# A fused scan and expert layer on one core: the router's VectorE work is placed in other slots

## The chip, the cores and the metric

The kernel runs on one core of one Trainium2 chip. The metric is the time of one execution on the device in microseconds (us). A core has TensorE (PE in the rows), VectorE (DVE), ScalarE (ACT), GpSimd (POOL) and SyncE (SP); here SyncE only issues transfers. The engines run in step through semaphores alone, and each of them takes its instructions strictly in the order in which they are written.

## The reference

```python
xn = layernorm(x)                                  # x: (2, 2048, 128)
# branch 1: a recurrence over time with 16 states per channel
dt = soft_clamp(softplus(xn @ Wdt.T + bdt), 0.001, 0.1, 0.5)
B, C = xn @ WB.T, xn @ WC.T
dA = exp(soft_clamp(dt[..., None] * A, -8, 8, 0.5))
h = dA_t * h + dt_t * B_t * x_t;  h *= min(20 / |h|, 1);  y_t = h @ C_t + Dp * x_t
# branch 2: 64 experts in 8 groups of 8, a shared expert, and a router
scores = sigmoid(xn @ router_w.T);  sfc = scores + correction_bias
# group score = sum of the two best of a group; the best 4 groups stay;
# the best 8 experts of these are picked; weights = scores / sum * 2.5
routed = sum_e combine[:, e] * (relu(xn @ up_w[e])**2 @ down_w[e])
shared = relu(xn @ shared_up_w)**2 @ shared_down_w
return x + y + routed + shared
```

## The kernel before, in words

The 4096 tokens are worked in 8 **chunks** of 512 (`CT`, `NCH`). A chunk has 34 **slots** (`SLOTS`): 2 for the shared expert and 32 for pairs of experts. Every engine has its own program, written out slot by slot; nothing reorders it, so the slot numbers in the code are the order of the work.

- In slot s TensorE makes the up product of slot s into one of two PSUM banks `U` (lines 1122 to 1124, three matmuls in split precision) and the down product of slot s-3 into `DN` (line 1172). The up product of s waits until the relu of s-2 has read its bank (`wait_read`).
- VectorE's slot s begins with the relu of slot s-1 times the gate (`mul`, line 880). In odd slots it runs the scan of state n over time (line 949), in even slots it multiplies a state by C (`ymul`, line 892). State n is scanned in slot 2n+1 and multiplied in slot 2n+2.
- ScalarE squares the relu (line 727, `square`) and makes the decay factors of a state ahead (lines 697 and 703).
- GpSimd multiplies the B rows of a state by dt*x two states ahead (line 531, `inject`) and adds the products of the states up into `yacc` (line 540): state n in slot 2n+2.
- SyncE issues the transfers in one order (`transfers`): for every state the rows of B and C (`rows`, into a ring of 6), for every two pairs the gate rows (`gates_in`, into a ring of 4), and at certain states x of a later chunk (`x_next`), the x for the result (`x_result`), and the stores of `rest` and of the result (`store_rest`, `store_result`). An issue that waits holds all issues behind it.

Beside the 34 slots every engine prepares the chunk ahead in the same loop (`prep(c + 1, slot)`, in chunks 0 to 6): statistics of x (VectorE, lines 810 and 814), the norm's factors (GpSimd), `xn` (ScalarE), its transposition and products (TensorE), and then the **router**. The router is a chain: `sfc` (VectorE), 32 maxima over groups of eight into `g8` (line 830), the group scores `g1a`, their maxima `gtop`, `g1b` and `g1c` (lines 838 to 851); `masked` on GpSimd (lines 469 and 472); `top8` and `picked` on VectorE (lines 857 to 867); `masked` again as the picked scores on GpSimd (line 486), their sum `wsum` (VectorE, line 870), the weights `cc` (GpSimd, lines 491 to 501), and in slot 27 TensorE's transposition of `cc` (line 1163), which the next chunk's gates come from. The projection for dt is called z (TensorE), then `zt`, `wexp`, `soft` (ScalarE).

One result of the chunk before is finished inside a chunk: `norms` (a maximum over the products of norm), `rest_sum`, and `result`, which adds x to the transposed sum in `res`, which `store_result` stores.

Of the kernel before, what the change touches and what calls it, by code (L numbers as in the profile page):

```python
# [29 lines left out]
ALU = mybir.AluOpType  # L30
# [3 lines left out]
P = 128  # L34
# [14 lines left out]
def layer_program(nc, x_in, wdt_in, bdt_in, wb_in, wc_in, alog_in, dp_in, rw_in, cbias_in,  # L49
# [20 lines left out]
    LAG = 3  # L70
    ABUFS = 4
# [25 lines left out]
    with ExitStack() as ctx:  # L97
# [46 lines left out]
        relu, act = sb("relu", [P, 2, CT]), sb("act", [P, ABUFS, CT])  # L144
# [113 lines left out]

        def state_bank(c, n):

            return DC[(c * N + n) % 3][:, :]
# [10 lines left out]
        DVE_PREP = 10  # L272
        TAKEN = -3.0e38
        POOL_PREP = 12
# [31 lines left out]
        def _(sp):  # L306
# [66 lines left out]
            def transfers(c, first, last):  # L373
                if first:
                    for n in range(BUFS):
                        rows(c, n)
                    for i in range(SBUFS):
                        gates_in(c, i)
                    for n in range(BUFS, N):
                        rows(c, n)  # L380
                        gates_in(c, n - BUFS + SBUFS)
                    for i in range(N - BUFS + SBUFS, N):
                        gates_in(c, i)
                    return
# [12 lines left out]
                gates_in(c, N - 2)  # L397
                gates_in(c, N - 1)
# [28 lines left out]
        def _(pool):  # L427
# [15 lines left out]
            def prep(pc, slot):  # L443
# [155 lines left out]
        def _(act_e):  # L599
# [37 lines left out]
            def prep(pc, slot):  # L637
                if slot == 2:
# [4 lines left out]
                if slot == 4:  # L643
# [3 lines left out]
                if slot == 7:  # L647
# [3 lines left out]
                if slot == 9:  # L651
# [9 lines left out]
                if slot == 8:  # L661
                    store_bc(pc)
# [60 lines left out]
            def square(c, slot):  # L723
                s = c * SLOTS + slot
                act_e.wait_ge(gated_done, s + 1)
                wait(act_e, down_done, s - ABUFS + 1)
                a.activation(act_at(c, slot), relu[:, slot % 2, :], ACT.Square).then_inc(sq_done, 1)  # L727
# [68 lines left out]
        def _(dve):  # L796
# [3 lines left out]
            def prep(pc, slot):  # L800
# [15 lines left out]
                if slot == 5:  # L816
# [23 lines left out]
                if slot == 16.5:  # L840
# [8 lines left out]
                if slot == 17.5:  # L849
                    ch.wait()  # L850
                    v.tensor_scalar(g1c[:, :], g1b[:, :], TAKEN, None, ALU.is_equal).then_inc(groups_ready, 1)
                if slot in (19.5, 20):
                    if slot == 19.5:
                        dve.wait_ge(masked_ready, pc)
                        alone(dve)
                    for k in range(KB // 2) if slot == 19.5 else range(KB // 2, KB):
# [15 lines left out]
            def mul(c, slot):  # L872
# [5 lines left out]
                wait(dve, sq_done, c * SLOTS + slot - 1)  # L878
                if pair >= 0:
                    v.scalar_tensor_tensor(out=relu[:, slot % 2, :], in0=U[slot % 2][:, :], scalar=0.0,  # L880
                                           in1=gate_rows[:, k // 2 % SBUFS, slot % 2, :],
                                           op0=ALU.max, op1=ALU.mult).then_inc(gated_done, 1)
                else:
                    v.tensor_scalar(relu[:, slot % 2, :], U[slot % 2][:, :], 0.0, None, ALU.max).then_inc(gated_done, 1)
# [29 lines left out]
            def chunk(c, first, last):  # L914
                if not last:
                    chains["v"] = Chain(dve, dve_prep, c * DVE_PREP)
                for slot in range(SLOTS):
# [11 lines left out]
                    if slot == 5 and not first:  # L929
                        norms(c - 1)  # L930
                    if not last:
                        prep(c + 1, slot - 0.5)
                    if slot == 20 and not first:
# [19 lines left out]
                assert last or chains["v"].n == DVE_PREP, chains["v"].n  # L953
# [164 lines left out]
        def _(pe):  # L1118
# [18 lines left out]
            def prep(pc, slot):  # L1137
                if slot == 4:
# [4 lines left out]
                if slot == 6:  # L1143
# [4 lines left out]
                if slot == 8:  # L1148
# [4 lines left out]
                if slot == 10:  # L1153
# [35 lines left out]
            def chunk(c, first, last):  # L1189
                for slot in range(SLOTS):  # L1190
# [19 lines left out]
                    if slot > 2 * NB + 2 and slot % (2 * NB) == 4:  # L1210
                        norms(c, slot // (2 * NB) - 1)
# [70 lines left out]
```

## Time and profile before

| what | number |
|---|---|
| runs of the kernel before | 539.44 us median of 3 (538.43 to 540.37) |
| the profiled execution's own time | 539.7 us |
| its span in the profile | 537.9 us |
| TensorE, VectorE, ScalarE, GpSimd busy | 91%, 89%, 85%, 80% of the span |
| mean granted TensorE clock | 0.981 of full speed |
| transfers | 149.31 MB, 278 GB/s on the mean |

The span is what the profile covers of the execution; 1.8 us lie around it. All four engines are busy for most of the time, so the table alone does not say which of them the others wait for.

### The profile page before, as it was taken

To read this page: it belongs to the slowest core of one execution; us is meant where nothing else is said; L and a number is where in the kernel's file an instruction comes from. 1 tells how busy PE (TensorE), PEld (TensorE's weight loads), DVE (VectorE), ACT (ScalarE), POOL (GpSimd) and SP (SyncE) were. 2 spreads that over 40 slices of the span, in tenths; PEclk is the share of its full clock that TensorE was granted. 3 is DMA by queue.
4 is the path that set the end of the run, shared out by engine and by line. 5 is a ranking of instruction groups with operands and counts; after the bars stand their busy time and mean duration, and the time that the engine had idled before them with its cause. 6 is when DMAs were issued, how large, how long until landed. Compare 5 with 4: busy or idle time off the path is not lost.

```text
span 537.9 us, 7842 instructions
## 1 busy us (share of the span) xinstructions
PE 491.0 (91%) x1668; PEld 276.0 (51%) x1668; DVE 481.0 (89%) x1142; ACT 455.4 (85%) x897; POOL 432.2 (80%) x408
## 2 busy tenths in 40 slices
PE   2359989999999998999899999999989998999996
PEld 1236545554455645565455544556455654555552
DVE  3748989999989999999999999899998999989995
ACT  3877898898989898898898989898988989879872
POOL 3679989786998879887897879988798878968760
PEclk9859999999999999999999999999999999999999
DMA  8978866998689977898769986899768987699951
GB/s 198 301 279 242 314 240 226 337 322 295 212 251 379 331 252 213 324 340 290 263 225 331 328 303 201 272 363 331 250 204 309 360 300 256 208 348 311 361 192 40
DMA packets 65648, 149.31 MB, mean 278 GB/s; under 512 B 14048, under 2 KB 31040, under 8 KB 65600
## 3 DMA queue, kind: packets, MB, share of 16 engines
q1 hardware_dynamic: 63728, 147.07, 80.1%
q10 hardware_dynamic: 1872, 1.75, 1.0%
q14 instruction: 35, 0.29, 0.2%
q8 instruction: 13, 0.21, 0.2%
HBM read 143.03 MB, written 5.77 MB: 277 GB/s over the span
## 4 chain that ended last, share of the span: by engine, by line
PE 53%; DVE 15%; issue 14%; POOL 12%; DMA 2%; ACT 2%; DVEq 0%; ACTq 0%; POOLq 0%; SPq 0%
PE DN L1172 25%; PE U L1122 8%; PE U L1123 7%; PE U L1124 7%; DVE DC L949 3%; DVE g L830 3%; DVE relu L880 3%; DVE bc_rows L892 2%; POOL yacc L540 2%; POOL bc_rows L531 2%; POOL wroot L499 1%; PE GR L1179 1%; PE M L1128 1%; PE M L1163 1%; POOL cc L491 1%
## 5 line engine op out<-in xcount | busy, mean ns | idle before, releaser
L1172 PE MATMUL DN<-act,down 128*128 128x512 f32 x512 | 261.8, 593 | 1.8 <-ACT act L727 1.8
L540 POOL TENSOR_TENSOR yacc<-yacc,bc_rows 128x512 f32<-128x512 f32 x120 | 154.5, 1287 | 65.1 <-DVE bc_rows L892 64.2
L727 ACT ACTIVATE act<-relu 128x512 f32<-128x512 f32 x272 | 169.5, 623 | 43.3 <-DVE relu L880 37.7
L880 DVE SCALAR_TENSOR_TENSOR relu<-U,gate_rows 128x512 f32<-128x512 f32 x256 | 174.7, 682 | 29.1 <-PE U L1124 13.4
L1122 PE MATMUL U<-x_hi,up_hi 128*128 128x512 f32 x256 | 166.6, 651 | 16.7 <-DVE relu L880 16.5
L531 POOL TENSOR_TENSOR bc_rows<-dtx_all,bc_rows 128x512 f32<-128x512 f32 x128 | 164.3, 1286 | 1.8 <-DMA bc_rows<-bc_dram 1.1
L949 DVE TENSOR_TENSOR_SCAN DC<-DC,carry,bc_rows 128x512 f32<-128x512 f32 x96 | 122.9, 1280 | 0.0
L1172 PEld LDWEIGHTS DN<-act,down 128*128 128x128 f32 x512 | 95.2, 188 | 28.3 <-ACT act L727 6.3
L1123 PE MATMUL U<-x_lo,up_hi 128*128 128x512 f32 x256 | 101.8, 398 | 0.0
L1124 PE MATMUL U<-x_hi,up_lo 128*128 128x512 f32 x256 | 101.6, 397 | 0.0
L697 ACT ACTIVATE DC<-dt_all,a 128x512 f32<-128x512 f32 x128 | 88.5, 691 | 13.0 <-DVE bc_rows L892 4.2
L1122 PEld LDWEIGHTS U<-x_hi,up_hi 128*128 128x128 f32 x256 | 48.6, 190 | 96.1 <-DVE relu L880 62.4
L892 DVE TENSOR_TENSOR bc_rows<-DC,bc_rows 128x512 f32<-128x512 f32 x120 | 81.5, 679 | 0.0
L703 ACT ACTIVATE DC<-DC 128x512 f32<-128x512 f32 x128 | 74.6, 583 | 0.7 <-issue 0.3
L719 ACT ACTIVATE hsq<-DC 128x512 bf16<-128x512 f32 x128 | 74.2, 580 | 0.0
L1123 PEld LDWEIGHTS U<-x_lo,up_hi 128*128 128x128 f32 x256 | 49.1, 192 | 31.4 <-issue 29.6
L1124 PEld LDWEIGHTS U<-x_hi,up_lo 128*128 128x128 f32 x256 | 48.6, 190 | 12.2
L949 DVE TENSOR_TENSOR_SCAN DC<-DC,bc_rows 128x512 f32<-128x512 f32 x32 | 39.0, 1220 | 2.6 <-ACT DC L703 2.6
L1172 PE MATMUL DN<-act,sdown 128*128 128x512 f32 x32 | 18.3, 657 | 3.0 <-ACT act L727 3.0
L830 DVE MAX8 g<-sfc 128x8 f32<-128x8 f32 x224 | 17.0, 151 | 0.0
L1179 PEld LDWEIGHTS GR<-hsq,ones_bf 128*32 128x32 bf16 x128 | 3.3, 92 | 24.3 <-issue 23.5
L721 ACT ACTIVATE carry<-DC 128x1 f32<-128x1 f32 x96 | 15.6, 162 | 0.0
(157 smaller groups left out, 439.2 us busy)
## 6 DMA issues: line engine op xcount, KB each, us to landing
bc_rows<-bc_dram SPq DMA_DIRECT2D x128, 512.0 KB, 5.7
gate_rows<-gate_dram SPq DMA_DIRECT2D x128, 512.0 KB, 5.5
xs<-in_L_attn_x SPq DMA_DIRECT2D x8, 256.0 KB, 4.8
down<-in_L_ffn_down_w SPq DMA_DIRECT2D x8, 256.0 KB, 5.1
xr<-in_L_attn_x SPq DMA_DIRECT2D x8, 256.0 KB, 9.0
rest_kept_dram<-rest SPq DMA_DIRECT2D x8, 256.0 KB, 6.1
out<-res SPq DMA_DIRECT2D x8, 256.0 KB, 4.4
dtx_all<-in_L_ffn_up_w SPq DMA_DIRECT2D x3, 512.0 KB, 5.5
```

The costliest lines, as they stand in the source:

```text
L531: g.tensor_tensor(b, dtx_all[:, sl(c)], b, ALU.mult).then_inc(dbp_done, 1)
L540: g.tensor_tensor(yacc[:, c % 2, :], yacc[:, c % 2, :], c_rows[:, (c * N + n) % BUFS, :], ALU.add).then_inc(yacc_done, 1)
L697: a.activation(state_bank(c, n), dt_all[:, sl(c)], ACT.Tanh, scale=a16[:, n:n + 1]).then_inc(tanh_done, 1)
L703: a.activation(state_bank(c, n), state_bank(c, n), ACT.Exp, scale=16.0).then_inc(exp_done, 1)
L727: a.activation(act_at(c, slot), relu[:, slot % 2, :], ACT.Square).then_inc(sq_done, 1)
L880: v.scalar_tensor_tensor(out=relu[:, slot % 2, :], in0=U[slot % 2][:, :], scalar=0.0, in1=gate_rows[:, k // 2 % SBUFS, slot % 2, :], op0=A ...
L892: v.tensor_tensor(dst, state_bank(c, n), c_rows[:, (c * N + n) % BUFS, :], ALU.mult).then_inc(ym_done, 1)
L949: v.tensor_tensor_scan(state_bank(c, n), state_bank(c, n), b_rows[:, (c * N + n) % BUFS, :], initial, ALU.mult, ALU.add).then_inc(scan_don ...
L1122: mm(dst, hi, x_hi[:, cols], start=start, stop=False)
L1123: mm(dst, hi, x_lo[:, cols], start=False, stop=False)
L1124: return mm(dst, lo, x_hi[:, cols], start=False, stop=stop)
L1172: mm(DN[:, :], w, act_at(c, slot), start=slot == 0, stop=slot == SLOTS - 1).then_inc(down_done, 1)
```

## The change

The router's VectorE steps and the steps that feed them move to other slots. `relu` has three buffers in place of two, so the relu of slot s waits for the square of s-3 and no longer of s-2. `xn`, its transposition, the logits and the tanh come one slot earlier; z and its first two ScalarE steps come two slots later. The statistics of x for the chunk after the next are made in slot 30 of a chunk and no longer at its begin, and so x is asked for at state 9 of the chunk ahead. GpSimd's first `masked` moves from slot 18 to 17. `norms` moves from slot 5 to 7, `result` from slot 20 to 24, and the first group of norm products on TensorE from slot 12 to 14.

```diff
-        relu, act = sb("relu", [P, 2, CT]), sb("act", [P, ABUFS, CT])
+        relu, act = sb("relu", [P, RBUFS, CT]), sb("act", [P, ABUFS, CT])
+        NORM_SLOTS = (14, 20, 28)
...
                         gates_in(c, n - BUFS + SBUFS)
+                        if n == 9:
+                            x_next(c + 1)
...
-                    if n == 0 and not last:
-                        x_next(c)
+                    if n == 9 and c < NCH - 2:
+                        x_next(c + 1)
...
-                if slot == 12:
+                if slot == 11:
                     pool.wait_ge(sig_tanh, pc + 1)
...
-                if slot == 18:
+                if slot == 17:
                     pool.wait_ge(groups_ready, pc)
...
-                if slot == 11:
+                if slot == 13:
                     act_e.wait_ge(z_done, pc + 1)
...
-                if slot == 13:
+                if slot == 15:
                     act_e.wait_ge(z_copied, pc + 1)
...
-                if slot in (13, 13.5, 14, 14.5):
-                    k = int(2 * (slot - 13))
+                if slot in (10, 11, 12, 13):
+                    k = slot - 10
...
-                if slot == 15.5:
+                if slot == 13.5:
                     op(v.tensor_tensor, g1a[:, :], g8[:, :, 0], g8[:, :, 1], ALU.add)
-                if slot == 16:
+                if slot == 14:
...
-                if slot == 17:
+                if slot in (15, 16):
                     ch.wait(True)
-                    for k in range(KB):
+                    for k in range(KB // 2) if slot == 15 else range(KB // 2, KB):
...
-                if slot == 17.5:
+                if slot == 16.5:
...
-                if slot in (19.5, 20):
-                    if slot == 19.5:
+                if slot in (18.5, 19.5):
+                    if slot == 18.5:
...
-                wait(dve, sq_done, c * SLOTS + slot - 1)
+                wait(dve, sq_done, c * SLOTS + slot + 1 - RBUFS)
...
-                    if slot == 5 and not first:
+                    if slot == 7 and not first:
                         norms(c - 1)
...
+                    if slot == 30 and c < NCH - 2:
+                        assert chains["v"].n == DVE_PREP, chains["v"].n
+                        chains["v"] = Chain(dve, dve_prep, (c + 1) * DVE_PREP)
+                        prep(c + 2, -0.5)
-                    if slot == 20 and not first:
+                    if slot == 24 and not first:
                         result(c - 1)
...
-                if slot == 10:
+                if slot == 12:
                     pe.wait_ge(sig_tanh, pc + 1)
...
-                    if slot > 2 * NB + 2 and slot % (2 * NB) == 4:
-                        norms(c, slot // (2 * NB) - 1)
+                    if slot in NORM_SLOTS:
+                        norms(c, NORM_SLOTS.index(slot))
```

The following rows are instructions in program order: line, operation, what it writes and reads, shape. First VectorE in slots 14 to 18 of a middle chunk before (`relu` opens a slot, `DC<-` is a scan, `bc_rows<-DC` a `ymul`):

```order
L830 MAX g<-sfc 128x8 x8
L949 SCALAR_TENSOR_TENSOR DC<-DC,carry,bc_rows 128x512
L880 SCALAR_TENSOR_TENSOR relu<-U,gate_rows 128x512
L892 TENSOR_TENSOR bc_rows<-DC,bc_rows 128x512
L805 TENSOR_TENSOR g1a<-g 128x32
L838 MAX gtop<-g1a 128x8 x4
L880 SCALAR_TENSOR_TENSOR relu<-U,gate_rows 128x512
L805 MEMSET gtop 128x4x4
L949 SCALAR_TENSOR_TENSOR DC<-DC,carry,bc_rows 128x512
L846 MATCH_REPLACE g1b<-gtop,g1a 128x8 x4
```

And VectorE now, from the end of slot 13 to slot 16:

```order
L837 MAX g<-sfc 128x8 x8
L887 SCALAR_TENSOR_TENSOR relu<-U,gate_rows 128x512
L899 TENSOR_TENSOR bc_rows<-DC,bc_rows 128x512
L812 TENSOR_TENSOR g1a<-g 128x32
L845 MAX gtop<-g1a 128x8 x4
L887 SCALAR_TENSOR_TENSOR relu<-U,gate_rows 128x512
L812 MEMSET gtop 128x4x4
L960 SCALAR_TENSOR_TENSOR DC<-DC,carry,bc_rows 128x512
L853 MATCH_REPLACE g1b<-gtop,g1a 128x8 x2
L887 SCALAR_TENSOR_TENSOR relu<-U,gate_rows 128x512
L899 TENSOR_TENSOR bc_rows<-DC,bc_rows 128x512
L853 MATCH_REPLACE g1b<-gtop,g1a 128x8 x2
```

The group scores, their maxima and half of the matches stand ahead of the `ymul` of slot 16 now; before they stood behind it.

GpSimd in slots 17 to 19 before (`yacc` is the adding up, `bc_rows<-dtx_all` an `inject`):

```order
L531 TENSOR_TENSOR bc_rows<-dtx_all,bc_rows 128x512
L540 TENSOR_TENSOR yacc<-yacc,bc_rows 128x512
L469 TENSOR_TENSOR masked<-sfc,g1c 128x256
L472 TENSOR_SCALAR masked<-masked 128x256
L531 TENSOR_TENSOR bc_rows<-dtx_all,bc_rows 128x512
L476 TENSOR_TENSOR root<-inv,sig 128x256
```

And GpSimd now, in the same place:

```order
L538 TENSOR_TENSOR bc_rows<-dtx_all,bc_rows 128x512
L476 TENSOR_TENSOR masked<-sfc,g1c 128x256
L479 TENSOR_SCALAR masked<-masked 128x256
L547 TENSOR_TENSOR yacc<-yacc,bc_rows 128x512
L538 TENSOR_TENSOR bc_rows<-dtx_all,bc_rows 128x512
L483 TENSOR_TENSOR root<-inv,sig 128x256
```

The two `masked` instructions stand ahead of the `yacc` of state 8 now and no longer behind it.

VectorE around `res` before, in slot 20, between the two halves of `top8`:

```order
L892 TENSOR_TENSOR bc_rows<-DC,bc_rows 128x512
L857 MAX top<-masked 128x8 x2
L909 TENSOR_TENSOR res<-M,xr 128x512
L857 MAX top<-masked 128x8 x2
L880 SCALAR_TENSOR_TENSOR relu<-U,gate_rows 128x512
```

And now, in slots 23 and 24, behind `wsum`:

```order
L960 SCALAR_TENSOR_TENSOR DC<-DC,carry,bc_rows 128x512
L877 TENSOR_REDUCE wsum<-masked 128x4
L887 SCALAR_TENSOR_TENSOR relu<-U,gate_rows 128x512
L899 TENSOR_TENSOR bc_rows<-DC,bc_rows 128x512
L916 TENSOR_TENSOR res<-M,xr 128x512
L887 SCALAR_TENSOR_TENSOR relu<-U,gate_rows 128x512
```

`res` comes four slots later. On SyncE's queue the store of `res` keeps its place, which is at state 15, ahead of that state's rows and of the last three loads of gate rows of the chunk.

## Rows read from the trace of the kernel before

**Rows 1.** The page's first part: busy us, share of the span, instructions.
```profile
PE 491.0 (91%) x1668; PEld 276.0 (51%) x1668; DVE 481.0 (89%) x1142; ACT 455.4 (85%) x897; POOL 432.2 (80%) x408
```

**Rows 2.** Waits of the engines: us in total, times, longest.
```profile
POOL yacc L540 <- DVE bc_rows L892: 64.2, 46, 3.9
...
PE U L1122 <- DVE relu L880: 16.5, 28, 2.7
...
DVE wsum L870 <- POOL masked L486: 3.1, 6, 0.9
```

**Rows 3.** Timeline of TensorE: first and last transposition of `cc` of seven.
```profile
85.63 0.62 PE L1163 MATMUL M<-ident,cc 128*64 128x128 f32 x4 [0.16 <-POOL cc L501]
...
462.46 0.63 PE L1163 MATMUL M<-ident,cc 128*64 128x128 f32 x4 [0.17 <-POOL cc L501]
```

**Rows 4.** Timeline of GpSimd in chunk 2: start, us, instruction, idle before.
```profile
189.91 1.27 POOL L540 TENSOR_TENSOR yacc<-yacc,bc_rows 128x512 f32<-128x512 f32 x1 [2.08 <-DVE bc_rows L892]
...
194.08 1.27 POOL L540 TENSOR_TENSOR yacc<-yacc,bc_rows 128x512 f32<-128x512 f32 x1 [1.65 <-DVE bc_rows L892]
195.31 0.63 POOL L469 TENSOR_TENSOR masked<-sfc,g1c 128x256 f32<-128x256 f32 x1
...
196.97 1.28 POOL L531 TENSOR_TENSOR bc_rows<-dtx_all,bc_rows 128x512 f32<-128x512 f32 x1
198.19 0.75 POOL L476 TENSOR_TENSOR root<-inv,sig 128x256 f32<-128x256 f32 x1
...
210.75 0.61 POOL L501 TENSOR_TENSOR cc<-cc,wroot 128x256 f32<-128x256 f32 x1 [0.18 <-POOL wroot L499]
```

**Rows 5.** Timeline of VectorE in chunk 2, to slot 0 of chunk 3.
```profile
180.02 0.69 DVE L880 SCALAR_TENSOR_TENSOR relu<-U,gate_rows 128x512 f32<-128x512 f32 x1 [0.31 <-PE U L1124]
...
181.63 0.69 DVE L880 SCALAR_TENSOR_TENSOR relu<-U,gate_rows 128x512 f32<-128x512 f32 x1 [0.33 <-issue]
...
189.76 0.21 DVE L805 TENSOR_TENSOR g1a<-g 128x32 f32<-128x32 f32 x1
...
190.40 0.67 DVE L880 SCALAR_TENSOR_TENSOR relu<-U,gate_rows 128x512 f32<-128x512 f32 x1
...
192.19 0.07 DVE L846 MATCH_VALUE_LOAD g1b<-gtop,g1a 128x8 f32 x1
...
192.72 0.68 DVE L880 SCALAR_TENSOR_TENSOR relu<-U,gate_rows 128x512 f32<-128x512 f32 x1
...
194.72 0.69 DVE L880 SCALAR_TENSOR_TENSOR relu<-U,gate_rows 128x512 f32<-128x512 f32 x1 [0.63 <-ACT act L727]
...
206.76 0.68 DVE L880 SCALAR_TENSOR_TENSOR relu<-U,gate_rows 128x512 f32<-128x512 f32 x1
...
212.84 0.69 DVE L880 SCALAR_TENSOR_TENSOR relu<-U,gate_rows 128x512 f32<-128x512 f32 x1
...
221.17 0.69 DVE L880 SCALAR_TENSOR_TENSOR relu<-U,gate_rows 128x512 f32<-128x512 f32 x1 [0.87 <-PE U L1124]
221.78 0.86 DVE L810 BATCH_NORM_STATS2 stats<-xs 128x6 f32<-128x128 f32 x4
```

**Rows 6.** Timeline of ScalarE in chunk 2: `wexp`, and the last step of `inv`.
```profile
183.43 0.63 ACT L660 ACTIVATE wexp<-zt 128x512 f32<-128x512 f32 x1
...
195.01 0.43 ACT L671 ACTIVATE inv<-inv 128x256 f32<-128x256 f32 x1
```

**Rows 7.** Waits of SyncE's queue: us in total, times, longest.
```profile
SPq L252 <- DVE res L909: 23.1, 8, 17.0
```

**Rows 8.** Timeline of SyncE's queue in chunk 2: the store and the rows behind it.
```profile
198.90 0.39 SPq L342 DMA_DIRECT2D out<-res  x1
201.17 0.32 SPq L357 DMA_DIRECT2D bc_rows<-bc_dram  x1
```

**Rows 9.** Gate rows' transfers from 160 to 250 us.
```profile
DMA to landing us min/median/max: 3.8/5.9/8.8
```

**Rows 10.** The load of gate rows issued at 157.94, third of three 0.6 us apart.
```profile
gate_rows<-gate_dram SPq DMA_DIRECT2D x1, 512.0 KB, 6.2
```

More of the change, by code:

```diff
@@ L70, in layer_program @@
     LAG = 3
+    RBUFS = 3
     ABUFS = 4
@@ L257, in act_at, with relu_at @@
             return act[:, (c * SLOTS + slot) % ABUFS, :]
+        def relu_at(c, slot):
+            return relu[:, (c * SLOTS + slot) % RBUFS, :]
         def state_bank(c, n):
@@ L271, in layer_program @@
         LEAD = 2
-        DVE_PREP = 10
+        DVE_PREP = 11
         TAKEN = -3.0e38
+        NORM_SLOTS = (14, 20, 28)
         POOL_PREP = 12
@@ L637, in prep @@
             def prep(pc, slot):
-                if slot == 2:
+                if slot == 1:
                     act_e.wait_ge(rstd_ready, pc + 1)
@@ L642, in prep @@
                     i.then_inc(xn_ready, 1)
-                if slot == 4:
+                if slot == 3:
                     act_e.wait_ge(xt_done, pc + 1)
@@ L646, in prep @@
                     a.activation(x_hi[:, par(pc)], M[:, :], ACT.Copy).then_inc(xhi_ready, 1)
-                if slot == 7:
+                if slot == 6:
                     act_e.wait_ge(lg_done, pc + 1)
@@ L650, in prep @@
                     a.activation(bc_all[:, :], M[0:E + 2 * N, :], ACT.Copy).then_inc(bc_ready, 1)
-                if slot == 9:
+                if slot == 8:
                     act_e.wait_ge(lgt_done, pc + 1)
@@ L654, in prep @@
                                  scale=0.5).then_inc(sig_tanh, 1)
-                if slot == 11:
+                if slot == 13:
                     act_e.wait_ge(z_done, pc + 1)
                     a.activation(zt[:, :], M[:, :], ACT.Relu, scale=-1.0, bias=zbias[:, 0:1]).then_inc(z_copied, 1)
-                if slot == 13:
+                if slot == 15:
                     act_e.wait_ge(z_copied, pc + 1)
                     a.activation(wexp[:, :], zt[:, :], ACT.Exp, scale=-1.0, bias=Z_TOP).then_inc(act_prep, 1)
-                if slot == 8:
+                if slot == 7:
                     store_bc(pc)
@@ L726, in square @@
                 wait(act_e, down_done, s - ABUFS + 1)
-                a.activation(act_at(c, slot), relu[:, slot % 2, :], ACT.Square).then_inc(sq_done, 1)
+                a.activation(act_at(c, slot), relu_at(c, slot), ACT.Square).then_inc(sq_done, 1)
             def split_up(q):
@@ L815, in prep @@
                     i.then_inc(var_ready, 1)
-                if slot == 5:
+                if slot == 4:
                     dve.wait_ge(xhi_ready, pc + 1)
@@ L819, in prep @@
                                     ALU.subtract).then_inc(xlo_ready, 1)
-                if slot == 10:
+                if slot == 9:
                     dve.wait_ge(sig_tanh, pc + 1)
@@ L839, in prep @@
                     ch.then(i)
-                if slot == 16.5:
+                if slot == 14.5:
                     op(v.memset, gtop[:, :, TOPG:], 3.0e38)
-                if slot == 17:
+                if slot in (15, 16):
                     ch.wait(True)
-                    for k in range(KB):
+                    for k in range(KB // 2) if slot == 15 else range(KB // 2, KB):
                         groups = slice(k * G, (k + 1) * G)
@@ L848, in prep @@
                     ch.then(i)
-                if slot == 17.5:
+                if slot == 16.5:
                     ch.wait()
                     v.tensor_scalar(g1c[:, :], g1b[:, :], TAKEN, None, ALU.is_equal).then_inc(groups_ready, 1)
-                if slot in (19.5, 20):
-                    if slot == 19.5:
+                if slot in (18.5, 19.5):
+                    if slot == 18.5:
                         dve.wait_ge(masked_ready, pc)
                         alone(dve)
-                    for k in range(KB // 2) if slot == 19.5 else range(KB // 2, KB):
+                    for k in range(KB // 2) if slot == 18.5 else range(KB // 2, KB):
                         i = v.max(top8[:, k, :], masked[:, k, :])
@@ L877, in mul @@
                 dve.wait_ge(up_done, c * SLOTS + slot + 1)
-                wait(dve, sq_done, c * SLOTS + slot - 1)
+                wait(dve, sq_done, c * SLOTS + slot + 1 - RBUFS)
                 if pair >= 0:
-                    v.scalar_tensor_tensor(out=relu[:, slot % 2, :], in0=U[slot % 2][:, :], scalar=0.0,
+                    v.scalar_tensor_tensor(out=relu_at(c, slot), in0=U[slot % 2][:, :], scalar=0.0,
                                            in1=gate_rows[:, k // 2 % SBUFS, slot % 2, :],
@@ L883, in mul @@
                 else:
-                    v.tensor_scalar(relu[:, slot % 2, :], U[slot % 2][:, :], 0.0, None, ALU.max).then_inc(gated_done, 1)
+                    v.tensor_scalar(relu_at(c, slot), U[slot % 2][:, :], 0.0, None, ALU.max).then_inc(gated_done, 1)
             def ymul(c, n):
@@ L914, in chunk @@
             def chunk(c, first, last):
-                if not last:
+                if first:
                     chains["v"] = Chain(dve, dve_prep, c * DVE_PREP)
@@ L928, in chunk @@
                         ymul(c, n - 1)
-                    if slot == 5 and not first:
+                    if slot == 7 and not first:
                         norms(c - 1)
-                    if not last:
+                    if not last and (slot or first):
                         prep(c + 1, slot - 0.5)
-                    if slot == 20 and not first:
+                    if slot == 30 and c < NCH - 2:
[3 more added lines that the diff above has]
+                    if slot == 24 and not first:
                         result(c - 1)
@@ L1137, in prep @@
             def prep(pc, slot):
-                if slot == 4:
+                if slot == 3:
                     pe.wait_ge(xn_ready, pc + 1)
@@ L1142, in prep @@
                     transposes(lambda k: xn[:, k, :]).then_inc(xt_done, 1)
-                if slot == 6:
+                if slot == 5:
                     pe.wait_ge(xlo_ready, pc + 1)
@@ L1147, in prep @@
                     three(M[0:E + 2 * N, :], proj_hi[:, 1, 0:E + 2 * N], proj_lo[:, 1, 0:E + 2 * N], par(pc)).then_inc(lg_done, 1)
-                if slot == 8:
+                if slot == 7:
                     pe.wait_ge(bc_ready, pc + 1)
@@ L1152, in prep @@
                     i.then_inc(lgt_done, 1)
-                if slot == 10:
+                if slot == 12:
                     pe.wait_ge(sig_tanh, pc + 1)
```

1 line of the change is left out of this document (removed).

## The prediction

> **What bounds the kernel now.** I read the busy shares first: TensorE 491.0, VectorE 481.0, ScalarE 455.4 and GpSimd 432.2 us of 537.9 [rows 1]. No engine is the bound by itself, so the waits come next. TensorE's up products wait 16.5 us for VectorE's relu in 28 cases, and GpSimd's adding up of states waits 64.2 us for VectorE's products [rows 2]. So VectorE is late somewhere. The timelines of one chunk say where. TensorE transposes `cc` at 85.63 us for the first and at 462.46 us for the last of seven times [rows 3], so a chunk takes 62.8 us, and everything below repeats 7 times at most, once for each chunk that prepares another. The last chunk has no router and is left as it is.
>
> In chunk 2 VectorE still waits for TensorE at slots 12 and 13 (0.31 and 0.33 us before the relus at 180.02 and 181.63); behind the relu of slot 13 stand the 32 maxima, and from there to the relu in slot 29 it has one large gap, 0.63 us for ScalarE's square at 194.72 [rows 5]. GpSimd is the other half. It waits 1.65 us for the product of state 8, starts `yacc` at 194.08, then does `masked` from 195.31 to 196.97, and goes on to `cc`, which ends at 210.75 + 0.61 = 211.36 [rows 4]. Nothing in that piece waits by more than some tenths, and TensorE's transposition waits for it, 0.16 us in the first and 0.17 us in the last chunk that has one [rows 3]. So the stretch from slot 16 to slot 27 is set by GpSimd: `yacc` of state 7 at 189.91, 21.45 us until `cc`, of which 1.65 us are a wait and 19.8 us work.
>
> **What the change does to that stretch.** `masked` takes 1.66 us (195.31 to 196.97) and now stands ahead of the `yacc` for which GpSimd waited 1.65 us [rows 4]. `g1c`, which it needs, is made in slot 17, while GpSimd is still busy with `inject` of state 10. The wait is filled: **-1.65 us a chunk**. This is the bound from above for this stretch, since 19.8 us of work stay.
>
> It is not all kept. Ahead of the product of state 7 (slot 16), VectorE now also does `g1a` and `gtop` (189.76 to 190.40, 0.64 us) and half of the matches (half of 192.19 to 192.72, 0.27 us), 0.91 us more than before [rows 5]. Of that 0.64 us can be paid by the gaps at 180.02 and 181.63, since the maxima now begin in slot 10, ahead of them [rows 5]. So the product of state 7 comes 0.27 us (all gaps used) to 0.91 us later (none); I take 0.45, nearer to the first because the maxima now stand in front of both gaps: **+0.45**. And behind the picked scores' sum VectorE now has `res` as well, which was paid for in slot 20. VectorE waited for those scores in six chunks, 3.1 us in all [rows 2], and GpSimd's instructions up to them are as many as before, so that wait stays or grows, and what is moved behind it comes on top of VectorE's run to slot 27. I give that 0.1 us, between 0 (GpSimd still comes last) and the 0.68 us that the relu at 192.72 takes for as many columns [rows 5]: **+0.1**. Together -1.1 us a chunk, between -1.65 and -0.05.
>
> **What it does behind that stretch.** On SyncE's queue the store of `res` stands ahead of the rows of state 15 and the last three loads of gate rows. The store waited 23.1 us for `res` in eight cases, 17.0 in the longest, which is the end of the program; the other seven took 6.1 us together, 0.87 each [rows 7]. So already before, SyncE got there before `res`, and issued it at 198.90 [rows 8]. Moving `res` by four slots holds the queue for four more slots, about 7 us (62.8 / 34 = 1.85 us a slot), and behind it stand the rows and the gate load that the relu of slot 28 reads (the relu at 212.84). In place of 2.3 us between the store and the next rows (198.90, 201.17 [rows 8]) these will follow at once: store 0.39, rows 0.32 [rows 8] and two tenths of gaps, so the gate load is issued 0.9 us after `res`. Its landing takes 3.8 to 8.8 us, 5.9 in the middle [rows 9]; third of three issued closely it took 6.2 [rows 10]. VectorE needs from behind `res` to that relu what it needs from the relu at 206.76 to that at 212.84, 6.1 us with a gap of a tenth, so 6.0 [rows 5]. With 5.9 the load is 0.9 + 5.9 - 6.0 = 0.8 us late; the ends are nothing (3.8) and 3.7 us (8.8). I take 0.8, since the middle row and the row of three agree within 0.3.
>
> Is that lateness paid? Before, VectorE had a reserve of 0.87 us behind slot 32 (the relu at 221.17), and the statistics came behind it, 0.86 us and some tenths for their second step [rows 5]. The change puts the statistics into slot 30, ahead of this reserve, which they use up. So the late relu goes on to TensorE whole: **+0.8 us** in each chunk that has both a `res` and a router, chunks 1 to 6. In chunk 0 there is no `res`. In the last there is no router, and VectorE waits for TensorE there, so 0.8 us are hidden.
>
> A rule of the Trainium skill speaks against this part of the change. "DMA: Bandwidth & Descriptors", section "Anatomy of one DMA", says that a semaphore's wait is held on the engine that issues, before dispatch, and that the transfer engines only work off their queues. The trace agrees: the rows at 201.17 stand behind the store at 198.90 in one order of issue [rows 8]. By the rule nothing behind the store can pass it while it waits.
>
> **Edits at nothing.** Three `relu` buffers remove the 0.63 us at 194.72 [rows 5]; VectorE then only reaches the wait for `masked` and for the picked scores earlier, so GpSimd's 19.8 us hide it. If GpSimd were not the last, this would give 0.63 us a chunk. `xn`, the logits and the tanh keep their distances and all move by one slot; z and norm's first group give TensorE the same matmuls two slots later, in slots where VectorE now lags. The statistics are ready before GpSimd asks, whose wait there was not in front of TensorE's work. x is asked for at state 9 and read in slot 30, some 20 slots for a transfer that takes far less than that; it also leaves the queue between the last gate rows and the next chunk's rows. `norms` at slot 7 sits where VectorE has as much room as at slot 5. Each of these can cost a tenth or two.
>
> **Sum.** Chunk 0: -1.1. Chunks 1 to 6: -1.1 + 0.8 = -0.3 each, -1.8. Together -2.9 us, from the profiled execution's 539.7 to 536.8. That execution stands 0.26 us above the median of the runs, so **536.5 us**. Its own range, with a tenth or two either way in each chunk and lateness between 0.4 and 1.1, is 533.5 to 539. Changes under 0.3%, 1.6 us, can't be told from none: the runs before span 1.9 us.
>
> **Rivals.**
> - *The gate rows come in time.* The shortest landing was 3.8 us [rows 9], and SyncE has moved nothing for some 7 us when this one is asked for, so the transfer engines may be empty. Lateness 0 up to a landing of 5.1 us; then 7 x -1.1 = -7.7 us, 531.7. Against it: store and rows are ahead of it in the same burst. The same page, in the same section, gives about 2.0 us plus the bytes at 436 GB/s; for 1.3 MB in a row that is an estimate of 5.0 us from the store's issue, in time by that formula. Chance 0.20.
> - *VectorE's crowding was the bound, not GpSimd.* Then the spread would also return TensorE's 16.5 us of waits for the relu [rows 2] whole, 523 from the profiled execution's 539.7. Against it: GpSimd's unbroken run to 211.36 [rows 4]. Chance 0.06.
> - *ScalarE becomes late.* `zt` and `wexp` move two slots towards the logarithm. `inv` ended at 195.44 [rows 6] and GpSimd took it at 198.19 [rows 4], 2.75 us later. GpSimd comes 1.66 us earlier now, and ScalarE gets two steps like the 0.63 us of `wexp` [rows 6] nearer to that place, so nothing is left if both count whole; if ScalarE is 0.9 us later than that, -1.1 becomes -0.2, and with the late gate rows the sum is 7 x -0.2 + 6 x 0.8 = +3.4; with half of it about nothing, 539.7. Chance 0.15.
> - *Slower: the gate rows come later still.* With a landing of 7.3 us, halfway from the middle to the longest [rows 9], the load is 2.2 us late and chunks 1 to 6 lose 1.1 each: 6 x 1.1 - 1.1 = +5.5, 545. It decides from a landing of 6.4 us on: then the six losses eat the seven gains. For it: 6.2 was measured for the third of three [rows 10]. Chance 0.21.
>
> The forecast keeps 0.38. **Faster** by over 0.3%: four fifths of the forecast's cases, the first two rivals: 0.55. **Within 0.3%**: the rest of the forecast and most of ScalarE's: 0.20. **Slower**: 0.25. The range reaches from below the first rival to halfway into the last: 530.5 to 543.
>
> **What would show it.** Right: GpSimd has no wait of over a microsecond ahead of the `yacc` of state 8, and `masked` stands ahead of it; SyncE's wait for `res` grows from 23 to some 65 us in all; a relu in slot 29 of chunks 1 to 6 that waits for its gate rows by 0.4 to 1.1 us, where none did; TensorE waits in slots 32 and 33. Wrong: a transposition of `cc` that waits no more, with TensorE unbroken before it, would say that GpSimd was not last; no wait for gate rows would make the time 5 us shorter; a `root` that waits for `inv` would say that ScalarE was pushed too far.

## The result and the profile after

The changed kernel takes **547.9 us** (median of 4 runs, 547.2 to 549.07). The kernel before, run beside it, takes 539.48 (4 runs). The ratio is 1.0156, with a 95% interval from 1.014 to 1.0173: slower by 8.4 us where 2.9 us of gain were forecast, and above the forecast's range. The profiled execution's span is 545.4 us at a mean granted clock of 0.98 of full speed, as before, so the clock has no part in it.

The page's busy times after (engine, us, share of the span, instructions):

```profile
PE 497.6 (91%) x1668; PEld 273.2 (50%) x1668; DVE 484.7 (89%) x1142; ACT 455.4 (83%) x897; POOL 430.2 (79%) x408
```

Against [rows 1] no engine has gained a share of the span, while the span grew by 7.5 us. So the waits come next (who waited for whom: us in total, times, longest), first those of the engines and then those of SyncE's queue:

```profile
DVE relu L887 <- DMA gate_rows<-gate_dram: 19.9, 8, 4.1
POOL bc_rows L538 <- DMA bc_rows<-bc_dram: 18.2, 7, 3.5
PE U L1132 <- DVE relu L887: 14.8, 32, 2.2
DVE wsum L877 <- POOL masked L493: 2.9, 6, 0.5
...
SPq L253 <- DVE res L916: 78.4, 8, 18.3
```

The waits of TensorE's matmuls for the relu and of VectorE for `masked` are about as in [rows 2]; TensorE's weight loads wait 88.6 us for the relu in all, where it was 62.4 before. SyncE's wait for `res` rose from 23.1 [rows 7] to 78.4 us, and two waits for transfers came with it. In the kernel before they were small, and the first of them only at the start of the program:

```profile
DVE relu L880 <- DMA gate_rows<-gate_dram: 3.8, 1, 3.8
POOL bc_rows L531 <- DMA bc_rows<-bc_dram: 1.1, 2, 0.9
```

SyncE's queue in chunk 2 (start, us to issue) shows how:

```profile
196.83 0.53 SPq L375 DMA_DIRECT2D gate_rows<-gate_dram  x1
206.18 0.40 SPq L347 DMA_DIRECT2D out<-res  x1
206.70 0.43 SPq L362 DMA_DIRECT2D bc_rows<-bc_dram  x1
207.18 1.83 SPq L375 DMA_DIRECT2D gate_rows<-gate_dram  x3
```

For 8.8 us, from 197.36 to 206.18, nothing is issued; then the store, the rows of state 15 and three gate loads go out within 2.8 us. The first of those three loads (issues from 207.1 to 207.6: size, us to landing) and VectorE at the relu in slot 29 that needs it:

```profile
gate_rows<-gate_dram SPq DMA_DIRECT2D x1, 512.0 KB, 7.2
```

```profile
205.41 0.68 DVE L916 TENSOR_TENSOR res<-M,xr 128x512 f32<-128x512 f32 x1
...
214.40 0.69 DVE L887 SCALAR_TENSOR_TENSOR relu<-U,gate_rows 128x512 f32<-128x512 f32 x1 [2.35 <-DMA gate_rows<-gate_dram]
```

GpSimd did what was forecast. In [rows 4] `masked` stood behind a `yacc` that had waited 1.65 us; now:

```profile
190.37 1.27 POOL L547 TENSOR_TENSOR yacc<-yacc,bc_rows 128x512 f32<-128x512 f32 x1 [1.38 <-DVE bc_rows L899]
...
192.84 0.63 POOL L476 TENSOR_TENSOR masked<-sfc,g1c 128x256 f32<-128x256 f32 x1
193.67 0.86 POOL L479 TENSOR_SCALAR masked<-masked 128x256 f32<-128x256 f32 x1 [0.20 <-POOL masked L476]
194.50 1.27 POOL L547 TENSOR_TENSOR yacc<-yacc,bc_rows 128x512 f32<-128x512 f32 x1
...
209.40 0.61 POOL L508 TENSOR_TENSOR cc<-cc,wroot 128x256 f32<-128x256 f32 x1 [0.18 <-POOL wroot L506]
```

The `yacc` of state 8 at 194.50 waits for nothing, and from 190.37 to the end of `cc` at 210.01 it is 19.64 us. The transpositions of `cc` on TensorE date gain and loss:

```profile
84.67 0.63 PE L1173 MATMUL M<-ident,cc 128*64 128x128 f32 x4 [0.18 <-POOL cc L508]
146.83 0.63 PE L1173 MATMUL M<-ident,cc 128*64 128x128 f32 x4
...
467.27 0.60 PE L1173 MATMUL M<-ident,cc 128*64 128x128 f32 x4
```

In chunk 0, which has no `res`, it comes 0.96 us earlier than in [rows 3]; in chunk 6 it comes 4.81 us later (467.27 against 462.46).

### The profile page after: what moved, and what is told of

Its sections match the earlier page's. It is cut to its first block, busy times and chain, and to the rows that moved or that the text cites. A ratio compares the mean times of both kernels' runs of the same rounds, so it can differ in the third digit from the quotient of the medians.

```text
span 545.4 us, 7849 instructions
## 1 busy us (share of the span) xinstructions
PE 497.6 (91%) x1668; PEld 273.2 (50%) x1668; DVE 484.7 (89%) x1142; ACT 455.4 (83%) x897; POOL 430.2 (79%) x408
## 4 chain that ended last, share of the span: by engine, by line
PE 33%; DVE 22%; issue 14%; POOL 11%; DMA 9%; ACT 9%; SPq 1%; DVEq 0%; ACTq 0%; POOLq 0%
PE DN L1182 16%; DMA gate_rows<-gate_dram 7%; PE U L1132 6%; DVE DC L960 5%; PE U L1134 4%; PE U L1133 4%; DVE relu L887 4%; DVE bc_rows L899 4%; POOL yacc L547 3%; DVE g L837 2%; POOL bc_rows L538 2%; ACT act L734 2%; ACT DC L710 2%; ACT hsq L726 1%; DVE sfc L829 1%
## 5 line engine op out<-in xcount | busy, mean ns | idle before, releaser
L538 POOL TENSOR_TENSOR bc_rows<-dtx_all,bc_rows 128x512 f32<-128x512 f32 x128 | 164.3, 1286 | 18.2 <-DMA bc_rows<-bc_dram 18.2
L1132 PE MATMUL U<-x_hi,up_hi 128*128 128x512 f32 x256 | 155.9, 609 | 15.1 <-DVE relu L887 14.8
L1132 PEld LDWEIGHTS U<-x_hi,up_hi 128*128 128x128 f32 x256 | 48.5, 190 | 114.3 <-DVE relu L887 88.6
L891 DVE TENSOR_SCALAR relu<-U 128x512 f32<-128x512 f32 x16 | 10.9, 682 | 5.6 <-PE U L1134 4.8
```

The lines of the kernel that those rows point to most:

```text
L538: g.tensor_tensor(b, dtx_all[:, sl(c)], b, ALU.mult).then_inc(dbp_done, 1)
L1132: mm(dst, hi, x_hi[:, cols], start=start, stop=False)
```

## The experiments

The theory from the trace: **the store of `res`, held in SyncE's queue, makes the gate rows late, and that is the whole loss.** Rivals: ScalarE, whose z steps moved towards its table loads; the statistics in slot 30; the late rows of the next chunk on GpSimd; VectorE's spread itself. "Before" was run beside each group of kernels (539.2 to 540.0 us).

**1. `result` in slot 20 again, the rest of the change kept.**

```diff
-                    if slot == 24 and not first:
+                    if slot == 20 and not first:
                         result(c - 1)
```

> The changed kernel with one thing put back: `result` in slot 20. Theory A (the later `res` holds SyncE's queue, and the gate rows behind it come 2.4 us late in chunks 1 to 6): the late gate rows go away and the gain of the first chunk, about 1 us, is kept in all seven: 531 to 533 us. Theory B (the router's new places, the statistics in slot 30 or z's new place make the chunks longer): the time stays near the changed kernel's, 544 to 548 us. Transposition of `cc` 62.7 us apart or more by B, 61.7 by A.

Measured: 534.12 us (4 runs, 533.86 to 534.6), ratio 0.9895 [0.9872, 0.9918]. SyncE waits 23.0 us for `res` again, and of the relu's waits for gate rows only the one at the start of the program is left (3.6). One number turns the change from 1.6% slower to 1.0% faster.

**2. Only that move, in the kernel before.**

```diff
-                    if slot == 20 and not first:
+                    if slot == 24 and not first:
                         result(c - 1)
```

> The kernel before with `result` in slot 24 and nothing else changed. Theory A: the gate rows come late here too; VectorE has its reserve of 0.9 us at the chunk's end, since the statistics stand behind it, so chunks 1 to 6 lose 2.4 - 0.9 = 1.5 us or a bit less: 545 to 549 us. Theory B: 538 to 541 us, as before.

Measured: 546.82 us (4 runs, 545.19 to 547.29), ratio 1.0131 [1.0108, 1.0154]. The move costs 7.1 us by itself, and the relu waits for gate rows as in the changed kernel. Without the start's 3.2 us this is 14.7 us of lateness, so about half of it reaches the end here, where the statistics still stand at the chunk's begin:

```profile
DVE relu L880 <- DMA gate_rows<-gate_dram: 17.9, 8, 3.2
```

**3. `result` stays in slot 24, the store is issued behind the chunk's last gate loads.** This leaves the move on VectorE and takes away only the place in the queue.

```diff
-                    if n == 15:
-                        store_result(c - 1)
...
                 gates_in(c, N - 2)
                 gates_in(c, N - 1)
+                store_result(c - 1)
```

> The changed kernel with `result` still in slot 24, but its store issued behind the chunk's last gate rows, so that nothing waits behind it. Theory A (it is the queue): 531 to 534 us, as with `result` in slot 20. Theory C (it is VectorE's 0.6 us in slot 24, behind the wait for the picked scores, that delays TensorE, or x's and the gate rows' traffic): 541 us or more.

Measured: 533.17 us (4 runs, 532.73 to 533.84), ratio 0.9879 [0.9856, 0.9903], 14.7 us below the changed kernel. VectorE's move of `res` costs nothing; the queue was all of it. The transpositions, to set beside those above:

```profile
83.92 0.63 PE L1172 MATMUL M<-ident,cc 128*64 128x128 f32 x4 [0.17 <-POOL cc L507]
146.03 0.62 PE L1172 MATMUL M<-ident,cc 128*64 128x128 f32 x4
...
455.64 0.60 PE L1172 MATMUL M<-ident,cc 128*64 128x128 f32 x4
```

From chunk 0 to chunk 6 the changed kernel needs 382.60 us, this one 371.72. The difference of 10.88 us is the sum of the five waits for gate rows in between (1.62, 2.35, 2.33, 2.33, 2.22: 10.85). Behind that lie two more, in chunks 6 and 7:

```profile
471.14 0.69 DVE L887 SCALAR_TENSOR_TENSOR relu<-U,gate_rows 128x512 f32<-128x512 f32 x1 [2.02 <-DMA gate_rows<-gate_dram]
...
528.15 0.69 DVE L887 SCALAR_TENSOR_TENSOR relu<-U,gate_rows 128x512 f32<-128x512 f32 x1 [2.91 <-DMA gate_rows<-gate_dram]
```

These 4.93 us lengthen the end of the program by about 2.9 (545.4 - 467.27 against 530.9 - 455.64), so some 2 us are hidden there.

**4. The store one load further back only**, behind the load that slot 28 needs. The rows of the next chunk and the last two gate loads are still held.

```diff
                     if n > 1:
                         gates_in(c, n - 2)
+                    if n == 15:
+                        store_result(c - 1)
                 gates_in(c, N - 2)
```

> The changed kernel with `result` in slot 24 and its store issued behind the rows of state 15 and one load of gate rows, ahead of the last two. Theory D (the late gate rows for slot 28 are the whole cost): those are in time now, and the time is that with the store last, 532 to 535 us. Theory E (the queue's later loads count too: the next chunk's first rows, for which GpSimd waits 2.6 us a chunk, and the gate rows of slots 30 to 33): a good part of the 14 us stays, 538 to 545 us.

Measured: 533.31 us (4 runs, 532.85 to 534.43), ratio 0.988 [0.9864, 0.9897], the same as with the store last. The queue is still held, and that is harmless now:

```profile
SPq L253 <- DVE res L916: 48.7, 8, 16.5
```

GpSimd's wait for the rows of the next chunk, 18.2 us in the changed kernel, is 4.7 us here, so this run alone doesn't clear these rows. Experiment 3 does: there the five waits for gate rows make up the whole difference between the two kernels, and nothing is left for the rows.

**5. The last two gate loads held back until the relu of slot 28 is done.** Why did the load take 7 us, where 5.9 was the middle one? This run is for that landing; the loads held back come late themselves, and the next chunk's rows behind them on the queue are held with them.

```diff
+                sp.wait_ge(gated_done, c * SLOTS + 29)
                 gates_in(c, N - 2)
                 gates_in(c, N - 1)
```

> The changed kernel, with the last two gate loads of chunks 1 to 6 held until the relu of slot 28 is done, so that only the store, the rows of state 15 and the first of the three gate loads are issued in one burst. This looks only at that load's landing (7.1 us in the changed kernel, 5.9 was the middle one of before) and at the wait of the relu of slot 28 (2.35 us). If the loads behind it share the transfer engines with it and so delay it, it lands in 5.5 to 6 us and the wait falls to some 1 us. If it is late for what stands ahead of it (store and rows), or for its own time, it stays at 7 us and the wait at 2.2 to 2.4. The time as a whole says nothing on this: the loads held back come late for the relus of slots 30 and 32 by some 5 us a chunk, 560 us or more.

Measured: 559.38 us (one run). The landing of the load in chunk 2, and the relu:

```profile
gate_rows<-gate_dram SPq DMA_DIRECT2D x1, 512.0 KB, 6.4
```

```profile
216.36 0.69 DVE L888 SCALAR_TENSOR_TENSOR relu<-U,gate_rows 128x512 f32<-128x512 f32 x1 [1.56 <-DMA gate_rows<-gate_dram]
```

From the load's issue to the relu that waits for it, the seven chunks take 6.4, 6.4, 5.1, 5.5, 5.3, 6.3 and 5.7 us here (mean 5.8), and 6.5, 7.2, 7.2, 7.1, 7.1, 6.9 and 7.8 in the changed kernel (mean 7.1). The mean falls by 1.3 us, and the lateness from 2.3 to 1.0 us. In chunk 1 it makes no difference (6.4 against 6.5), and the later chunks differ in more than this edit, since the loads held back shift the program; so this one run doesn't show by itself that the loads issued *behind* the one that is waited for delay it. Two things in the other traces speak for it. In the three kernels that issue this burst whole (the changed one, experiments 2 and 10) all 21 first loads landed in 6.5 to 7.8 us, and none of the seven here took more than 6.4. And among the other gate loads of chunks 1 to 7 in all 14 traces, those issued with two transfers of SyncE under way landed in 4.9 us (median of 92) with nothing issued in the next 2.5 us, in 6.2 (79) with two transfers issued there and in 6.8 (27) with three.

**6. Two relu buffers**, on the kernel of experiment 1.

```diff
-    RBUFS = 3
+    RBUFS = 2
```

> The changed kernel with `result` in slot 20 and two `relu` buffers in place of three. The prediction's step (GpSimd's run hides the relu's wait for the square): same time as with three, within 1 us. Rival (VectorE is the last in slots 17 to 27): 0.6 us a chunk longer, +4 us.

Measured: 541.29 us (10 runs, 539.55 to 542.29), ratio 1.0029 [1.0014, 1.0043], 7.2 us above experiment 1. The relu waits for ScalarE's square where it waited 0.63 us before [rows 5], and by more:

```profile
194.49 0.69 DVE L887 SCALAR_TENSOR_TENSOR relu<-U,gate_rows 128x512 f32<-128x512 f32 x1 [1.24 <-ACT act L734]
```

GpSimd waits in turn, at the `yacc` of state 10, for whose product it did not wait in the kernel before:

```profile
202.49 1.27 POOL L547 TENSOR_TENSOR yacc<-yacc,bc_rows 128x512 f32<-128x512 f32 x1 [1.26 <-DVE bc_rows L899]
```

From the `yacc` of state 7 to the end of `cc` it takes 21.04 us in chunk 2, against 19.84 in experiment 1 (188.97 to 208.81) and 21.45 before [rows 4].

**7. Three relu buffers alone, in the kernel before.**

```diff
-        relu, act = sb("relu", [P, 2, CT]), sb("act", [P, ABUFS, CT])
+        relu, act = sb("relu", [P, RBUFS, CT]), sb("act", [P, ABUFS, CT])
...
-                wait(dve, sq_done, c * SLOTS + slot - 1)
+                wait(dve, sq_done, c * SLOTS + slot + 1 - RBUFS)
```

> The kernel before with three `relu` buffers and nothing else changed. Theory G (GpSimd's run from the product of state 7 to `cc` sets slots 16 to 27, as the prediction has it): the wait of 0.6 us a chunk goes elsewhere, 538 to 540 us. Theory V (VectorE's queue is what is late there, and the second buffer held it): 0.6 us a chunk and more, 533 to 536 us.

Measured: 538.54 us (6 runs, 537.73 to 539.24), ratio 0.9979 [0.9962, 0.9995]: a gain of 0.2%, at most 0.4%. GpSimd's `yacc` of state 8 still waits 1.65 us for its product, as in [rows 4]. So neither half gains by itself: the buffers give 0.2%, the spread without them is 0.3% slower (experiment 6), and both together give 1.0%.

**8. GpSimd's first `masked` in slot 18 again**, on the kernel of experiment 3.

```diff
-                if slot == 17:
+                if slot == 18:
                     pool.wait_ge(groups_ready, pc)
```

> The changed kernel with the store issued last (533.2 us), and GpSimd's first `masked` back in slot 18. Theory G: GpSimd has its wait ahead of state 8's `yacc` again and 1.66 us of work behind it, so 0.8 to 1.6 us a chunk are lost: 539 to 544 us. Theory V: the time stays within 1.5 us of 533.2.

Measured: 547.81 us (4 runs, 547.48 to 548.63), ratio 1.0145 [1.0128, 1.0162], 14.6 us above experiment 3. This is more than `masked`'s own 1.66 us, because the maxima that read it stand a slot earlier now and VectorE waits in each of the seven chunks:

```profile
DVE top L863 <- POOL masked L478: 18.2, 7, 2.9
```

**9. The statistics at the chunk's begin again**, on the kernel of experiment 3.

```diff
-                if first:
+                if not last:
                     chains["v"] = Chain(dve, dve_prep, c * DVE_PREP)
...
-                    if not last and (slot or first):
+                    if not last:
                         prep(c + 1, slot - 0.5)
-                    if slot == 30 and c < NCH - 2:
-                        assert chains["v"].n == DVE_PREP, chains["v"].n
-                        chains["v"] = Chain(dve, dve_prep, (c + 1) * DVE_PREP)
-                        prep(c + 2, -0.5)
```

> The changed kernel with the store issued last (533.2 us), and the statistics of x back at the chunk's begin. If the statistics in slot 30 take VectorE's reserve, as the prediction has it, and no gate rows are late there, it makes no difference, within 1.5 us of 533.2. Rival: `xn`, one slot earlier now, waits for the statistics, and this costs 0.5 us or more a chunk, 537 us or more.

Measured: 534.27 us (4 runs, 534.26 to 537.45), ratio 0.9911 [0.9879, 0.9943]. Its interval overlaps that of experiment 3; where nothing is late, the place of the statistics makes no difference that these runs tell.

**10. The same edit on the changed kernel**, where the gate rows are late.

> The changed kernel, with the next chunk's statistics on VectorE back at the chunk's begin in place of slot 30; the store stays where it holds the queue. The gate rows are as late as in the changed kernel (2 us and more in each chunk). By the prediction's step, the statistics in slot 30 use up VectorE's reserve behind slot 32, so that the lateness costs its whole length: with the reserve of 0.87 us back, chunks 1 to 6 should lose 0.8 us less each, 4 to 5 us in all, about 543 from 547.9. If the reserve isn't the reason (in the kernel with the store issued last the same edit made no gain, 534.27 beside 533.17), the time stays within 1.5 us of 547.9.

Measured: 543.37 us (4 runs, 542.29 to 544.43), ratio 1.0081 [1.0059, 1.0103], 4.5 us below the changed kernel. The gate rows are late as before:

```profile
DVE relu L887 <- DMA gate_rows<-gate_dram: 18.1, 8, 3.4
```

Without the wait at the start (3.4 here, 4.1 in the changed kernel) the lateness is 14.7 us here and 15.8 there. The losses against experiments 9 and 3 are 9.1 and 14.7 us. So with the statistics at the begin the loss is 62% of the lateness, with the statistics in slot 30 it is 93%.

The traces show the reserve more closely. In chunks 1 to 5 the late relus wait 10.85 us in all in both kernels. From the relu of slot 27 to that of slot 33 the changed kernel loses 10.1 us of them against experiment 3, and this one 4.5 us against experiment 9. Some 4 us more of this kernel's loss come later, between slot 33 and slot 27 of the next chunk: ScalarE's `xn` waits 9.3 us for GpSimd's norm factors, 5.8 in experiment 9. That fits the late rows on GpSimd (17.0 us of waits here), but no run tells them apart.

**11. ScalarE's square of slot 16 ahead of the second table load**, on the kernel of experiment 3. There TensorE waits for this square in each chunk that prepares another, by 0.7 to 0.9 us; in the kernel before, where `zt` and `wexp` stand two slots earlier, it waited for it by 0.3 us at most. In chunk 2 (start, us, idle before):

```profile
193.02 1.12 PE L1181 MATMUL DN<-act,down 128*128 128x512 f32 x2 [0.73 <-ACT act L733]
```

```diff
+                if slot == 17 and c < NCH - 1:
+                    square(c, slot - 1)
                 if n < N and slot % 2 == 1:
                     decay_exp(*divmod(c * N + n + 1, N))
-                if slot:
+                if slot and not (slot == 17 and c < NCH - 1):
                     square(c, slot - 1)
```

> The kernel with the store issued last (533.17 us, period of a chunk 61.9), and on ScalarE the square of slot 16 now stands ahead of the decay's exp, and so of the second table load, in each chunk that prepares another. In that kernel TensorE's down product waits 0.73 us a chunk (8.5 us in 9) for this square. If TensorE is the one that is late there, 7 x 0.73 = 5.1 us come back: about 528, and that wait is gone. Rival: VectorE, which had next to no gap from slot 10 to slot 27 in that kernel, is the bound there; then the wait moves on to VectorE's relu or to GpSimd's scores and the time stays at 532 to 534. Second rival: the exp comes 0.6 us later, VectorE's scan of state 9 waits for it, and it is slower, 535 or more.

Measured: 533.48 us (4 runs, 531.92 to 534.54), ratio 0.9884 [0.9859, 0.991]: no gain. The down product of slot 16 no longer waits, but the next one does, for the square of slot 17, which now stands behind the table load:

```profile
195.40 1.13 PE L1183 MATMUL DN<-act,down 128*128 128x512 f32 x2 [0.87 <-ACT act L735]
```

The scan of state 9, which stands behind the exp, waits too, by 0.35 us. So the wait only moved one product on, and the run can't tell what the kernel would be worth without it, nor whether VectorE is then the bound. How full the engines are is read in experiment 3, from the transposition of `cc` in chunk 1 to the one in chunk 2 (length, then busy us and instructions of PE, PEld, DVE, ACT, POOL, granted clock, DMA share, GB/s):

```profile
146.03:207.98 61.95, 60.41 (x209) 33.69 (x210) 59.65 (x141) 55.57 (x116) 52.85 (x51) 1.00 0.87 292
```

VectorE has 2.3 us without work in it and TensorE 1.5, at a granted clock of 1.00, the upper level: both are nearly full.

**12. `result` in slot 20 on the kernel of experiment 11.**

> The kernel with the square ahead and the store issued last, with the result made in slot 20 again. If the place of the result on VectorE costs nothing once the store is out of the queue's way, it stands within 1 us of the one with the result in slot 24; the picked scores are then summed later by the 0.7 us that the result takes, so if GpSimd or the path to cc is last it is slower by up to 7 x 0.5 = 3.5 us.

Measured: 536.48 us (4 runs, 535.96 to 536.82), ratio 0.9944 [0.9927, 0.9961], 3.0 us above experiment 11. TensorE's transposition waits for `cc` in chunks 1 to 6, by 0.16 to 0.47 us, which it does not in experiment 11. That fits `res` ahead of the picked scores' sum, but experiment 1 has `result` in slot 20 too, waits in the same way, and is 2.4 us faster; what the place of the store and of the square add to it isn't told apart and stays open.

## Why the prediction was wrong

- **GpSimd's wait is filled by `masked`** (-1.1 us a chunk, seven times): the mechanism was right, and the size nearly. `yacc` to `cc` was 19.8 us of work and is 19.64. Without the late gate rows the period falls from 62.81 us ([rows 3], six periods) to 61.95 in experiment 3, by 0.86, and the time by 6.5 us against the kernel before that was run beside it, where the first rival had 7.7. But it needs the third relu buffer, which the prediction put at nothing (below). That GpSimd stays last holds in experiment 1, where the transposition of `cc` waits for it in all seven chunks. From chunk 1 on it waits neither in the changed kernel nor in experiment 3, where VectorE and TensorE are nearly full. Of the two gaps that were read as VectorE's waits for TensorE, the row at 181.63 names "issue" and not TensorE.
- **The gate load behind the store is late** (+0.8 us): this step failed, by its size. Its terms were 0.9 + 5.9 - 6.0. In chunk 2 the load is issued 1.09 us after the end of `res` (207.18 - 206.09) and lands 7.2 us later, and VectorE needs 5.96 us (206.09 to 214.40 - 2.35): 1.09 + 7.2 - 5.96 = 2.33, and 2.35 is measured. So the landing is the mis-sized term: 7.1 us on the mean of seven where 5.9 was put. It was taken from a middle row [rows 9] and from the third load of three [rows 10]; both leave out that two more loads of the same size go out right behind it. In experiment 5, where these are held back, the mean is 5.8. The slower rival had this case: landing 7.3, 2.2 us late, 545; what it still lacks is in the next points.
- **Chunks 1 to 6 pay the lateness whole, since the statistics use up VectorE's reserve**: right for chunks 1 to 5, 10.1 of 10.85 us, and experiment 10 shows the reserve, 4.5 of 10.85. Chunk 6 was wrong: the code puts statistics into slot 30 only where a chunk after the next follows (`c < NCH - 2`, chunks 0 to 5), so chunk 6 keeps its reserve and pays 0.9 of 2.02 us.
- **In the last chunk it is hidden**: only in part. There the relu is late by 2.91 us, the most of all chunks. About 0.9 us of this are hidden, some 2.0 lengthen the program.
- **SyncE's queue is held for some 7 us**: 8.8 us in chunk 2. The Trainium skill's page "DMA: Bandwidth & Descriptors", section "Anatomy of one DMA", has the wait on the side that issues. The trace agrees, with no issue between 197.36 and 206.18 and then five within 2.8 us. The same section of the Trainium skill fits its figures to single transfers on GpSimd's path; the estimate of 5.0 us from the store's issue to the landing of the gate rows applied them to three transfers in a row from SyncE. Measured were 8.2 (206.18 to 214.40), and the measurement decides.
- **Three relu buffers at nothing, hidden by GpSimd**: wrong. Alone they give 1.4 us, but with the spread they are worth 7.2 us (experiment 6), about 1.0 us a chunk. The cover was that GpSimd came to VectorE's products after they were made. Filling its wait brings GpSimd there sooner, and with two buffers it waits 1.26 us at the next such place. The prediction named a price without cover (0.63 us a chunk) and kept the cover.
- **ScalarE becomes late**, a rival: the store moved back alone recovers the loss while `zt` and `wexp` keep their new slots, so this rival has no part in the loss. `root` doesn't wait for `inv` in the changed kernel (196.97 us in chunk 2). What did appear is TensorE's wait of 0.7 us for a square, and experiment 11 gained nothing by moving it.

The sum, as measured on medians: from before to experiment 3 -6.3 us (539.48 to 533.17), and from there to the changed kernel +14.7; together +8.4. By the prediction's terms it was -7.7 and +4.8.

## What to carry to other kernels

When a step is moved whose result a queue stores, move the store's place in that queue with it, or put it behind what is needed sooner: in these runs a held queue cost nothing as long as the first load behind it was not yet due, and moving the store one load back was enough. When a queue has been held, price the landings for the whole burst that is let go, with the issues behind the load that matters, and not by a middle landing. And an edit that is worth nothing because another engine covers it must be priced again when the same change makes that engine earlier.

## What the runs showed of the hardware

A transfer lands later when more are issued right behind it. Of the burst in chunk 2, the store of 256 KB landed 2.5 us after its issue, the rows of 512 KB 5.5, and the first gate load 7.2; with what follows it held back the first took 5.1 to 6.4 us over the seven chunks, against 6.5 to 7.8. The gate loads of all traces go the same way: 4.9 us on the median with nothing issued in the 2.5 us behind, 6.8 with three transfers, each with two under way at the issue. How the share is divided among transfers under way at the same time was not measured.
